# GpSimd's early order: zeroing the context values ahead of the first power, and asking for the output weights and later query weights once the context's value weights are there

## The chip, the cores and the metric

One Trainium2 chip, all eight of its cores. Each core computes one batch row of 256 tokens by 256 features and reads every weight itself from HBM; the cores exchange nothing. The metric is the device time of the slowest core in microseconds (us), the median over runs.

## The reference, cut to what matters

Two blocks, each a cross attention and a feed-forward layer, all with residuals. The change lies in the first attention (self attention and attention to a context of 64 rows, both with 16 heads of 128 in 8 groups). Its core:

```python
ln_out = _ln(hidden_states, ln_w, ln_b)
q = _fp8_linear_pertensor(ln_out, wq, wq_scale, q_in_scale).reshape(b, s, g, hpg, d)
q = _ln(q, qln_w, qln_b)
k = _fp8_linear_pertensor(ln_out, wk, wk_scale, k_in_scale).reshape(b, s, g, d)
k = _ln(k, kln_w, kln_b)
v = _fp8_linear_pertensor(ln_out, wv, wv_scale, v_in_scale).reshape(b, s, g, d)
core = _gqa(q, k, v).reshape(b, s, nh * d)
qx = _fp8_linear_pertensor(ln_out, wqx, wqx_scale, qx_in_scale).reshape(b, s, g, hpg, d)
qx = _ln(qx, qxln_w, qxln_b)
kvx = jnp.einsum('bsi,oi->bso', cond, w_kv_x)
kx, vx = jnp.split(kvx, 2, axis=-1)
...
xout = _gqa(qx, kx, vx).reshape(b, s, nh * d)
cat = jnp.concatenate([core, xout], axis=-1)
catq = _div_clamp_fp8(cat, proj_smooth)
return jnp.einsum('bsi,oi->bso', catq, wproj) * (proj_in_scale * proj_w_scale)
```

After it come a mixture of eight experts, a second cross attention with int8-like rounding and an adapter layer.

## The kernel before

Every engine has one instruction stream, written out by hand, with semaphores between the streams; nothing is scheduled by a tool. The first attention is one function per engine (`sync`, `gpsimd`, `scalar`, `vector`, `tensor`), the later layers are another set, whose early parts are put beside the heads of the attention, one step `n` at a time (`beside(n)`).

What is loaded, and by whom. GpSimd (POOL in the profile) asks for the key and value weights `w_kv` (four halves of 512 KB: k0, k1, v0, v1), the query weights `w_q` (eight groups of 512 KB, each holding the self and the context queries of two heads) and the output weights `w_out` (one transfer; the weights lie in HBM as 4-byte floats and `w_out` is kept as BF16, so 4 MB are read for 2 MB kept). SyncE (SP) asks for `x`, the parameters, the context, and the context's weights `w_kvx`: its key half (two transfers of 512 KB) at once, its value half (two more) after `w_v0` has landed:

```python
sp.wait_ge(w_v0_in, 16)
context_in(1, w_vx_in)
```

SP's next requests are those of the later layers: a gate, the experts' `late_up` (2304 KB) and `late_down` (1152 KB), and seven tensors of the second attention that count on one semaphore, `a1_in`; `late_bk` is the last of them. They wait for `freed`, which is the second count of `vx_done`, because they lie where the early tiles lay.

TensorE's order (PE in the profile) is fixed. It transposes `x` between two stretches of empty products that keep it busy (`keep_busy`, line 58), then keys half 0 (line 732 with `w_kv`), queries of group 0 (line 732 with `w_q`), keys half 1, context keys (745), values. At step n = -2 it does

```python
scores(0)
values(0, 1)
queries(1)
values(1, 1)
keys_transposed(1)
context_values(0)
queries(2)
context_values(1)
```

where `keys_transposed` is line 779 and `context_values` is line 762, which needs both value halves of `w_kvx`. Then `queries_transposed(1)` (line 815) follows, and from step 0 on a head per step; `queries(3)` stands at step 0, `queries(4)` at step 2, and each waits for its own `w_q`. `projected(0)`, the first use of `w_out`, is at step 3.

VectorE (DVE) computes the statistics of `x` (lines 466 to 471), normalises it (477), clips and rounds the scaled inputs to FP8 (483, 485) and splits them (499, 513) for the projections. At step 5 it stands before `weights_whole(0)` (line 1359), which waits for all of `a1_in`. ScalarE copies context values out of PSUM into `vx` (line 312), a tile that GpSimd has zeroed before: `vx` holds two blocks, of which only one half of the partitions is written.

GpSimd also computes every reciprocal root with a power (line 231). The first of these, for `x`, holds up VectorE's line 477. At step 4 it asks for `up_high` (line 1189, 2304 KB from `in_up` into the `w_q` tile).

Of the kernel before, what the change touches and what calls it, by code (L numbers as in the profile page):

```python
# [33 lines left out]
class Ticks:  # L34
# [5 lines left out]
    def tick(self, instruction):  # L40
        self.count += 1
        return instruction.then_inc(self.semaphore, 1)

    def settle(self):

        self.engine.wait_ge(self.semaphore, self.count)


def wait(engine, semaphore, value):

    if value > 0:
        engine.wait_ge(semaphore, value)
# [20 lines left out]
def attention_layer0(nc, sem, sb, early_sb, ps, P, work, w_q, xs_parts, x, ctxT, x1, x1_ready, ident, minus_half,  # L73
# [38 lines left out]
    vx = sb("vx", [2 * SC, TT, NG])  # L112
# [77 lines left out]
    def group_at(step, ahead):  # L190

        g, odd = divmod(step + ahead, 2)
        return g if not odd and 0 <= g < G else None
# [19 lines left out]
    def gpsimd(pool, beside):  # L213
        pool_ticks = Ticks(pool, pool_order)
        tick, settle = pool_ticks.tick, pool_ticks.settle


        def keys_or_values_in(which, half, loaded):
            nc.gpsimd.dma_start(w_kv[:, which, half].rearrange("p t n -> p (t n)"), P["w_kv"][which, half]
                                ).then_inc(loaded, 16)  # L220

        def queries_in(g):
            nc.gpsimd.dma_start(w_q[:, g].rearrange("p t n -> p (t n)"), P["w_q"][g]).then_inc(w_q_in[g], 16)

        def output_in():
            nc.gpsimd.dma_start(w_out[:].rearrange("p c n -> p (c n)"), P["w_out"]).then_inc(w_out_in, 16)

        def power(var, out, var_ready, value, ready):
            pool.wait_ge(var_ready, value)
            rows, columns = out.shape  # L230
            nc.gpsimd.tensor_tensor(out, var, minus_half[0:rows, 0:columns], ALU.pow).then_inc(ready, 1)  # L231

        def keys_power(half):
            power(k_var[:, half].rearrange("p t g -> p (t g)"), k_rstd[:, half].rearrange("p t g -> p (t g)"),
                  k_var_ready, half + 1, k_rstd_ready)

        def queries_power(g):
            wait(pool, q_norm0_ready, g)
            power(q_var[:].rearrange("p t j -> p (t j)"), q_rstd[:].rearrange("p t j -> p (t j)"),
                  q_var_ready, g + 1, q_rstd_ready)  # L240

        def queries_normalised(g):

            pool.wait_ge(q_shift_ready, g + 1)
            wait(pool, qT_done, 2 * g)
            for j in range(4):
                cols = slice(j * HD, (j + 1) * HD)
                last = nc.gpsimd.tensor_scalar(q_norm[:, 0, cols], q_raw[:, g % 2, 0, cols], q_rstd[:, 0, j:j + 1],  # L248
                                               q_shift[:, j:j + 1], ALU.mult, ALU.add)
            last.then_inc(q_norm0_ready, 1)  # L250

        nc.gpsimd.memset(minus_half[:], -0.5).then_inc(consts_ready, 1)
        tick(nc.gpsimd.memset(ident[:], 0.0))
        keys_or_values_in(0, 0, w_k0_in)
        settle()
        nc.gpsimd.affine_select(out=ident[:], in_=ident[:], compare_op=ALU.not_equal, fill=1.0, base=0,  # L256
                                pattern=[[-1, 128]], channel_multiplier=1).then_inc(consts_ready, 1)
        queries_in(0)
        keys_or_values_in(0, 1, w_k1_in)
        pool.wait_ge(consts_ready, 2)  # L260
        power(mv[:, :, 1], rstd[:], x_var_ready, 1, x_rstd_ready)
        keys_or_values_in(1, 0, w_v0_in)
        keys_or_values_in(1, 1, w_v1_in)
        for g in range(1, 4):
            queries_in(g)
        output_in()
        nc.gpsimd.memset(vx[:], 0.0).then_inc(blocks_zeroed, 1)
        keys_power(0)
        queries_power(0)
        power(kx_var[:], kx_rstd[:], kx_var_ready, 1, kx_rstd_ready)  # L270
        keys_power(1)
        for g in range(4, G):
            queries_in(g)
        for n in STEPS:
            if (g := group_at(n, 4)) is not None:
                queries_power(g)
            if (g := group_at(n, 4)) is not None:
                queries_normalised(g)
            beside(n)
# [436 lines left out]
    def tensor(pe, beside):  # L716
# [168 lines left out]
        for n in STEPS:  # L885
# [27 lines left out]
            beside(n)  # L913

    return Programs(sync=sync, gpsimd=gpsimd, scalar=scalar, vector=vector, tensor=tensor)


# [1184 lines left out]
```

## Time and profile before

| | |
|---|---|
| median of 3 runs | 188.6 us (188.54 to 188.96) |
| the profiled execution's own time | 188.57 us |
| its span on the slowest core (core 0) | 186.9 us, so 1.67 us lie around the span |
| spans of the other cores | 184.7 to 185.9 us |
| PE busy / DVE busy / ACT busy / POOL busy | 87% / 75% / 59% / 29% |
| mean granted TensorE clock, by core | 0.967 to 0.984 |

Times in rows are us from the start of the span. A share of busy time is an average over stages with different limits, so the stages are read one by one. The granted clock 1.0 is 2.4 GHz and 0.5 is 1.2 GHz. A DMA row gives the time from its request to its landing.

### The profile page before, as it was taken

Reading aid. Unit: us, or ns where it says so; the run is one execution under the profiler, and the core shown is the slowest. Engines: PE = TensorE matmul, PEld = TensorE weight load, DVE = VectorE, ACT = ScalarE, POOL = GpSimd, SP = SyncE. Lnnn points to the kernel's source line nnn. Section 1 sums busy time; section 2 is a strip of 40 time slices with the busy share of each in tenths; the row PEclk is TensorE's granted clock in tenths of the full one; section 3 lists DMA queues with packets and bytes.
Section 4 is the critical chain, followed back from the end, with each engine's and each line's share of the span. In section 5 each row is a group of like instructions: output and inputs, shape, how many; then the busy total and the mean of one; then the engine's idle time right before and its main releaser. Section 6 shows DMA issues by size and latency. Waiting matters only on the chain.

```text
span 186.9 us, 3521 instructions; the slowest of 8 cores (184.7 to 186.9 us)
## 1 busy us (share of the span) xinstructions
PE 163.1 (87%) x1096; PEld 143.1 (77%) x1096; DVE 141.0 (75%) x526; ACT 109.5 (59%) x334; POOL 53.5 (29%) x87
## 2 busy tenths in 40 slices
PE   4969869239999999999999999898999999888870
PEld 4968458117699999998998889797999987586660
DVE  2799988720488897999999989677797948588461
ACT  3175577303789897786889698762555554352310
POOL 5922607340084517060444400002030202000500
PEclk9999999855999999999999999999999999999999
DMA  4999999992049982760000000000000000000001
GB/s 91 248 326 308 314 206 183 224 331 108 4 171 341 314 245 57 256 250 4 0 2 0 4 0 0 5 0 2 0 4 0 0 0 4 0 0 4 0 2 58
DMA packets 6343, 18.99 MB, mean 102 GB/s; under 512 B 1772, under 2 KB 3380, under 8 KB 5812
## 3 DMA queue, kind: packets, MB, share of 16 engines
q0 software_dynamic: 2016, 10.75, 21.1%
q1 hardware_dynamic: 4308, 8.01, 13.8%
q8 instruction: 9, 0.15, 0.3%
q14 instruction: 10, 0.08, 0.1%
HBM read 20.59 MB, written 0.26 MB: 112 GB/s over the span
## 4 chain that ended last, share of the span: by engine, by line
PE 43%; DMA 20%; DVE 18%; ACT 11%; issue 4%; POOL 1%; DVEq 0%; SPq 0%; ACTq 0%; POOLq 0%
DMA a_w_kvx<-in_w_kvx 12%; PE ps L1774 7%; DMA a_w_kv<-in_w_kv 7%; PE ps L732 5%; PE ps L1789 4%; ACT a_p L369 3%; PE ps L762 3%; PE ps L856 3%; PE ps L829 2%; DVE a_q_stats L522 2%; ACT a_px L371 2%; DVE a_top L626 2%; PE ps L1825 2%; DVE work L618 2%; DMA x<-in_x 1%
## 5 line engine op out<-in xcount | busy, mean ns | idle before, releaser
L231 POOL TENSOR_TENSOR a_q_rstd<-a_q_var,minus_half 128x8 f32<-128x8 f32 x8 | 13.2, 1650 | 42.2 <-DVE a_q_var L526 42.2
L369 ACT ACTIVATE a_p<-ps,a_top 128x256 f32<-128x256 f32 x32 | 15.4, 481 | 12.2 <-DVE a_top L627 12.1
L829 PE MATMUL ps<-work 128*128 128x256 f32 x64 | 20.0, 395 | 1.1 <-DVE a_kxT L575 1.1
L58 PE MATMUL ps<-ident 128*128 128x128 f32 x120 | 17.7, 305 | 2.6 <-POOL ident L256 2.6
L58 PEld LDWEIGHTS ps<-ident 128*128 128x128 f32 x120 | 16.9, 220 | 3.1 <-POOL ident L256 2.6
L732 PE MATMUL ps<-w_q,xs_parts 128*128 128x256 f32 x128 | 18.9, 304 | 0.3 <-ACT work L361 0.3
L732 PEld LDWEIGHTS ps<-w_q,xs_parts 128*128 128x128 f32 x128 | 17.3, 204 | 1.7 <-issue 1.5
L1166 POOL TENSOR_TENSOR late_rstd<-late_mv,minus_half 128x1 f32<-128x1 f32 x6 | 3.5, 586 | 52.4 <-DVE late_mv L1427 52.4
L856 PE MATMUL ps<-a_pT,work 128*128 128x256 f32 x64 | 17.4, 394 | 1.1 <-ACT a_pxT L378 1.1
L1774 PE MATMUL ps<-w_q,xs_parts 128*128 128x256 f32 x100 | 17.0, 295 | 0.3 <-issue 0.3
L626 DVE TENSOR_REDUCE a_top<-ps 128x1 f32<-128x256 f32 x32 | 13.4, 418 | 4.4 <-PE ps L830 3.9
L522 DVE BATCH_NORM_STATS2 a_q_stats<-work 128x6 f32<-128x256 f32 x28 | 10.1, 419 | 8.3 <-ACT work L355 8.3
L248 POOL TENSOR_SCALAR work<-work,a_q_rstd,a_q_shift 128x128 f32<-128x128 f32 x28 | 14.6, 533 | 2.6 <-DVE a_q_shift L610 2.6
L1774 PEld LDWEIGHTS ps<-w_q,xs_parts 128*128 128x128 f32 x100 | 13.5, 189 | 1.3 <-issue 0.4
L385 ACT ACTIVATE a_y<-ps,a_inv_smooth 128x256 bf16<-128x256 f32 x32 | 13.7, 495 | 1.0 <-PE ps L858 1.0
L830 PEld LDWEIGHTS ps<-a_kxT,work 128*128 128x128 f32 x64 | 12.1, 190 | 1.7
L856 PEld LDWEIGHTS ps<-a_pT,work 128*128 128x128 f32 x64 | 10.9, 190 | 2.4 <-ACT a_pxT L378 1.5
L636 DVE TENSOR_SCALAR a_p<-a_p,a_total 128x256 f32<-128x256 f32 x32 | 11.3, 354 | 1.1
L762 PE MATMUL ps<-a_w_kvx,ctxT 128*128 128x512 f32 x8 | 5.6, 843 | 6.2 <-DMA a_w_kvx<-in_w_kvx 6.2
L1241 ACT ACTIVATE late_th<-ps,late_half 128x128 f32<-128x128 f32 x18 | 6.6, 368 | 7.3 <-PE ps L1774 5.4
L829 PEld LDWEIGHTS ps<-work 128*128 128x128 f32 x64 | 9.7, 192 | 1.3 <-ACT work L348 1.3
L1789 PE MATMUL ps<-late_down,late_hT 128*128 128x256 f32 x36 | 10.7, 384 | 0.0
(240 smaller groups left out, 418.2 us busy)
## 6 DMA issues: line engine op xcount, KB each, us to landing
w_q<-in_w_q POOLq DMA_DIRECT2D x8, 512.0 KB, 12.6
late_up<-in_up SPq DMA_DIRECT2D x1, 2304.0 KB, 12.9
w_q<-in_up POOLq DMA_DIRECT2D x1, 2304.0 KB, 11.0
a_w_kv<-in_w_kv POOLq DMA_DIRECT2D x4, 512.0 KB, 12.7
a_w_kvx<-in_w_kvx SPq DMA_DIRECT2D x4, 512.0 KB, 15.2
a_w_out<-in_w_out POOLq DMA_DIRECT2D x1, 2048.0 KB, 31.0
late_down<-in_down SPq DMA_DIRECT2D x1, 1152.0 KB, 15.4
late_w_kv<-in_a_wkv SPq DMA_DIRECT2D x1, 512.0 KB, 15.0
```

The lines of the kernel that those rows point to most:

```text
L58: nc.tensor.matmul(bank[:, 0:128], ident[:], ident[:], start=True, stop=True)
L231: nc.gpsimd.tensor_tensor(out, var, minus_half[0:rows, 0:columns], ALU.pow).then_inc(ready, 1)
L248: last = nc.gpsimd.tensor_scalar(q_norm[:, 0, cols], q_raw[:, g % 2, 0, cols], q_rstd[:, 0, j:j + 1], q_shift[:, j:j + 1], ALU.mult, ALU.add)
L369: nc.scalar.activation(p[:, s, t], ps_s[:, t, 0:S], ACT.Exp, bias=top[:, s, t, 0:1], accum_out=total[:, s, t, 0:1])
L385: last = nc.scalar.activation(y[:, i % 2, part * S:(part + 1) * S], ps_o[i][:, part, :], ACT.Copy, scale=inv_smooth[:, c:c + 1])
L522: tick(nc.vector.bn_stats(stats.rearrange("p a n -> p (a n)"), src.rearrange("p (a f) -> p f a", a=2)))
L626: nc.vector.tensor_reduce(top[:, s, t, 0:1], ps_s[:, t, 0:S], AX.X, ALU.max, negate=True)
L732: last = nc.tensor.matmul(out, part[:, kind, kt, rows], w[:, kt], start=kt + n == 0, stop=kt + n == KT)
L829: nc.tensor.matmul(ps_s[:, t, 0:S], qT[:, g % 2, 0, rows], kT[:, g, :], start=True, stop=True)
L856: nc.tensor.matmul(ps_o[i][:, 0, :], v[:, k, cols], pT[:, s, k, :], start=k == 0, stop=k == TT - 1)
L1774: last = nc.tensor.matmul(ps[:, up_bank(u), 0:2 * HID], rows_part[:, t, kt], up_part[:, kt], start=kt + n == 0, stop=kt + n == KT + len(pa ...
L1789: nc.tensor.matmul(ps[:, SUM_BANKS[t], 0:D], hT[:, s], down[:, e], start=u % NE == 0, stop=u % NE == NE - 1).then_inc(down_done, 1)
```

## The change

`vx` is zeroed ahead of the first power instead of after the early requests; `w_q` of group 3 and `w_out` are asked for later, behind a wait for both value halves of `w_kvx`, which stands after the second power of the keys and ahead of the requests for groups 4 to 7. No work is added or taken away.

```diff
         queries_in(0)
         keys_or_values_in(0, 1, w_k1_in)
+        nc.gpsimd.memset(vx[:], 0.0).then_inc(blocks_zeroed, 1)
         pool.wait_ge(consts_ready, 2)
         power(mv[:, :, 1], rstd[:], x_var_ready, 1, x_rstd_ready)
         keys_or_values_in(1, 0, w_v0_in)
         keys_or_values_in(1, 1, w_v1_in)
-        for g in range(1, 4):
+        for g in range(1, 3):
             queries_in(g)
-        output_in()
-        nc.gpsimd.memset(vx[:], 0.0).then_inc(blocks_zeroed, 1)
         keys_power(0)
         queries_power(0)
         power(kx_var[:], kx_rstd[:], kx_var_ready, 1, kx_rstd_ready)
         keys_power(1)
+
+        pool.wait_ge(w_vx_in, 32)
+        queries_in(3)
+        output_in()
         for g in range(4, G):
             queries_in(g)
```

On GpSimd, at the beginning of the program, around the power for `x` (`a_x_rstd`), the order changes so (+ is the changed kernel, - the one before):

```order
 L223 DMA w_q<-in_w_q 128x1024
 L219 DMA a_w_kv<-in_w_kv 128x1024
+L260 MEMSET a_vx 128x2048
 L231 TENSOR_TENSOR a_x_rstd<-a_x_mv,minus_half 128x2
 L219 DMA a_w_kv<-in_w_kv 128x1024 x2
-L223 DMA w_q<-in_w_q 128x1024 x3
-L226 DMA a_w_out<-in_w_out 128x8192
-L267 MEMSET a_vx 128x2048
+L223 DMA w_q<-in_w_q 128x1024 x2
```

The zeroing has moved up past the power and past seven requests, and two of those requests are gone from here.

On GpSimd, further down, between the powers for keys and context keys and the power for the queries of group 1 (`a_q_rstd`), the two requests come back:

```order
 L231 TENSOR_TENSOR a_q_rstd<-a_q_var,minus_half 128x8
 L231 TENSOR_TENSOR a_kx_rstd<-a_kx_var,minus_half 128x4
 L231 TENSOR_TENSOR a_k_rstd<-a_k_var,minus_half 128x8
+L223 DMA w_q<-in_w_q 128x1024
+L226 DMA a_w_out<-in_w_out 128x8192
 L223 DMA w_q<-in_w_q 128x1024 x4
```

They have moved past four powers, and now stand ahead of the four requests for groups 4 to 7 in GpSimd's DMA queue; SP's, PE's, DVE's and ACT's orders are as before.

## Rows read from the trace of the kernel before

**Rows 1.** The page: its head.
```profile
span 186.9 us, 3521 instructions; the slowest of 8 cores (184.7 to 186.9 us)
```

**Rows 2.** The chain that ended last, core 0: start, us, what.
```profile
18.53 21.53 DMA a_w_kvx<-in_w_kvx
```

**Rows 3.** PE on core 0: start, us, instruction, [idle before <- releaser].
```profile
32.95 1.09 PE L779 MATMUL ps<-ident,a_k_norm 128*128 128x128 f32 x8
40.20 3.75 PE L762 MATMUL ps<-a_w_kvx,ctxT 128*128 128x512 f32 x4 [6.15 <-DMA a_w_kvx<-in_w_kvx]
...
46.74 1.88 PE L762 MATMUL ps<-a_w_kvx,ctxT 128*128 128x512 f32 x4
48.46 1.04 PE L815 MATMUL ps<-ident,work 128*128 128x128 f32 x8
...
60.69 2.15 PE L732 MATMUL ps<-w_q,xs_parts 128*128 128x256 f32 x16
```

**Rows 4.** Windows of core 0: busy us by engine, PE clock, DMA share, GB/s.
```profile
40.00:45.00 5.00, 4.80 (x10) 2.77 (x11) 0.00 (x0) 1.00 (x2) 0.00 (x0) 0.50 0.71 239
...
50.00:55.00 5.00, 4.73 (x35) 4.36 (x35) 3.98 (x18) 4.45 (x14) 2.88 (x4) 1.00 0.23 71
```

**Rows 5.** PE on core 6, from 46 us on.
```profile
46.19 1.04 PE L815 MATMUL ps<-ident,work 128*128 128x128 f32 x8
```

**Rows 6.** GpSimd on core 0, in order of time.
```profile
3.02 0.54 POOL L219 DMA_DIRECT2D a_w_kv<-in_w_kv  x1
4.94 0.72 POOL L231 TENSOR_TENSOR a_x_rstd<-a_x_mv,minus_half 128x2 f32<-128x2 f32 x1 [1.39 <-DVE a_x_mv L471]
...
6.75 1.60 POOL L223 DMA_DIRECT2D w_q<-in_w_q  x3
...
8.82 1.88 POOL L267 MEMSET a_vx<- 128x2048 f32 x1
...
29.00 1.64 POOL L231 TENSOR_TENSOR a_k_rstd<-a_k_var,minus_half 128x8 f32<-128x8 f32 x1 [5.66 <-DVE a_k_var L526]
30.58 2.20 POOL L223 DMA_DIRECT2D w_q<-in_w_q  x4
...
73.25 0.63 POOL L1189 DMA_DIRECT2D w_q<-in_up  x1
```

**Rows 7.** DVE on core 0, in order of time.
```profile
5.70 0.73 DVE L477 TENSOR_SCALAR a_z<-x,a_x_mv,a_x_rstd 128x256 f32<-128x256 f32 x2
...
9.25 1.60 DVE L483 TENSOR_SCALAR a_clipped_in<-a_y_in 128x512 f16<-128x512 bf16 x1
...
11.48 0.29 DVE L483 TENSOR_SCALAR a_clipped_in<-a_y_in 128x512 f16<-128x512 bf16 x1
...
77.70 0.68 DVE L1359 TENSOR_REDUCE late_w_amax<-late_w_raw 128x2 f32<-128x512 f32 x1
```

**Rows 8.** PE on core 0 near the start.
```profile
7.42 1.06 PE L723 MATMUL ps<-ident,a_z 128*128 128x128 f32 x4
...
16.96 2.02 PE L732 MATMUL ps<-a_w_kv,xs_parts 128*128 128x512 f32 x8
```

**Rows 9.** DMA requests of core 0, six stretches: KB each, median us to landing.
```profile
a_w_kv<-in_w_kv POOLq DMA_DIRECT2D x1, 512.0 KB, 12.9
...
w_q<-in_w_q POOLq DMA_DIRECT2D x1, 512.0 KB, 17.4
...
w_q<-in_w_q POOLq DMA_DIRECT2D x2, 512.0 KB, 12.6
...
late_up<-in_up SPq DMA_DIRECT2D x1, 2304.0 KB, 12.9
...
late_bk<-in_a_bk SPq DMA_DIRECT2D x1, 1.0 KB, 15.3
...
w_q<-in_up POOLq DMA_DIRECT2D x1, 2304.0 KB, 11.0
```

**Rows 10.** SP's request for the last tensor of `a1_in`, core 0.
```profile
57.45 5.43 SPq L1116 DMA_DIRECT2D late_bk<-in_a_bk  x1
```

## The prediction

> **What bounds the kernel now.** I read the page first, then the spans of the cores, the chain that ended last, TensorE's order of time around the longest link of that chain, the windows with the clock, and last the DMA requests and the engines' early stretch. The longest link on the slowest core, whose span is 186.9 us [rows 1], is not work but one transfer: the value half of the context's weights is asked for when `w_v0` has landed and is 21.5 us under way, to 40.1 [rows 2]. TensorE has finished the key transposes at 34.04 and then stands for 6.15 us in front of `context_values(0)` [rows 3]. After the wait it is slow as well: the granted clock from 40 to 45 us is 0.50, the lower of the two levels, 1.2 GHz [rows 4], and the stretch from 40.20 to the transposes at 48.46 takes 8.26 us [rows 3]. The reader should see three things there: a late transfer, an engine with nothing else in its order, and the price of its coldness behind it.
>
> Which core counts? Core 6 starts the same transposes at 46.19 and has the shortest span, 184.7; core 0 starts them at 48.46 with 186.9 [rows 1, 3, 5]. The remainders are 138.5 and 138.4. So from line 815 on all cores run alike, and the end moves with the start of line 815.
>
> **The zeroing, moved up.** What it removes: VectorE's first clip takes 1.60 us, from 9.25 to 10.85, and the same instruction 0.29 later on [rows 7]; GpSimd's zeroing lasts from 8.82 to 10.70 [rows 6]. I read the missing 1.31 us as VectorE held up by the zeroing. The other end is that the first clip is slow for a reason of its own, and nothing is gained. I take 1.31, since the clip ends 0.15 after the zeroing. By the Trainium skill ("SBUF — State Buffer", "SBUF: two separate sides") a GpSimd instruction and a VectorE one in a two-port mode exclude each other for a whole instruction; the trace agrees, the clip ending 0.15 us behind the zeroing, and without such a rule the sum would be 1.0 us worse.
>
> What it costs: in its new place it starts when the request for `w_k1` is issued, 3.02 + 0.54 = 3.56, and ends at 5.44, so the power starts at 5.44 rather than 4.94 [rows 6]: 0.5 us later, or up to about 0.9 if small VectorE operations ahead of the power are held up too. The normalised `x` is there at 5.70 + 0.73 = 6.43 now, and TensorE comes to it only at 7.42, out of its empty products [rows 7, 8]. This cover of 0.99 us hides either value; without it, the delay would be paid in full. The requests behind the power (`v0`, `v1`, two groups of queries) are 0.5 later, behind a queue that still has `w_k1` to deliver, so nothing waits for that.
>
> How much of 1.31 arrives: `w_k1` lands at 3.02 + 12.9 = 15.92 [rows 6, 9], and TensorE is at its keys at 16.96 [rows 8]. So 1.04 can be used; I take **-1.0**, between 0 and -1.3.
>
> **The requests, moved down.** At 18.53, GpSimd's queue now still has `v1`, `q1`, `q2`, `q3` and `w_out` to bring. In the change only 1.5 MB of these (`v1`, `q1`, `q2`) stand beside the 1 MB wanted. A rate: `q3`, the third request of the row at 6.75, is asked for at about 7.8 and lands 17.4 later, at 25.2; the last query weights, asked for at about 32.2, land at 44.8 [rows 6, 9]. Between these 19.6 us bring `w_out` (4 MB read), the context's 1 MB and four groups (2 MB): 7 MB, 0.36 MB per us. So 2.5 MB take 7.0 us, and the value weights land at about 25.5; the worst is today's 40.1. TensorE wants them at 34.04 - 1.0 = 33.0. So the wait goes: **-6.15**. The clock does not fall then: four products of line 762 at full clock take 48.46 - 46.74 = 1.72 and the queries 2.15 [rows 3], so 1.72 + 2.15 + 1.72 = 5.59 instead of 8.26: **-2.7**. Sum so far -9.8 (0 if the landing stays).
>
> The new wait on GpSimd is behind the second power of the keys, which ends at 30.64 [rows 6], now 29.6; the weights are there at 25.5, so it costs nothing. Behind it are six requests (some 0.55 each [rows 6], 3.3 us, to 32.9) and then the power of group 1's queries, for line 815 at 38.7, 5.8 us later. Each us of a landing after 29.6 would move that power toward line 815.
>
> **What is late next.** The DMA queue is empty from about 25.5 to 29.6, and these 4 us are not given back. GpSimd then asks for 0.5 + 4 + 2 = 6.5 MB, 18.2 us at 0.36, to 47.8. SP's requests for the later layers follow `context_values(1)`: now at 46.74 + 1.88 = 48.62 [rows 3], to an idle queue; then at 38.8, with 9.0 us of GpSimd's transfers unfinished. Their last, `late_bk`, lands at 57.45 + 15.3 = 72.75 [rows 9, 10], 24.1 after 48.62, with some 3.9 us of DMA idleness in it (share 0.23 over five us [rows 4]). VectorE needs all of them at 77.70 [rows 7], then at 67.9. With the 9.0 us ahead and the idleness filled: 38.8 + 24.1 - 3.9 + 9.0 = 68.0, so 0.1 late. But GpSimd asks for `up_high` at 73.25 [rows 6], now half a us after that landing, then at 63.4, 4.6 us before it. `up_high` alone takes 11.0 us [rows 9]. If it yields, VectorE waits 0.1; if both share evenly, 4.6 us become 9.2 and it waits **+4.8**; if it goes first, 11.1. No row shows the two together; I take the even share, as the middle. VectorE's order stands still then, and with it the scores of the next head, so the wait is paid in full.
>
> **Sum.** -1.0 - 6.15 - 2.7 + 4.8 = -5.0. The profiled execution took 188.57, the median is 188.6, so both give 183.6 us.
>
> **Rivals.** *Nothing comes late*: the later weights arrive in time since the 4 MB are read faster or `up_high` yields: 188.6 - 9.8 = 178.8. For it: 0.1 us without `up_high`. Against it: the idle 4 us.
>
> *TensorE waits for the queries of group 4*: it wants them at 60.69 - 9.8 = 50.9 [rows 3]; `q3`, `w_out` and `q4`, 5 MB, are through at 29.6 + 14.0 = 43.6 undisturbed. But `late_up`, asked for at about 39.8, takes 12.9 alone [rows 9], to 52.7; if its long rows take turns with the short ones of `q4`, and 2.4 us of `w_out` come in between, `q4` lands at up to 55.1: a wait of 1.8 to 4.2 us, and the fall of the clock behind it again, up to 2.7. The later weights then have their time. 188.6 - 9.8 + 4.2 + 2.7 = 185.7, at least 180.6. Against it: two tiny transfers with many rows go ahead of `late_up` in SP's queue.
>
> *Slower*: `up_high` and the four query groups go ahead of the short rows of `a1_in`, row for row, so that VectorE waits 11.1 us: 178.8 + 11.1 = 189.9. It decides once `a1_in` lands 10 us after VectorE wants it, at 77.9. For it: up to 4.6 us of 1 KB and 2 KB rows are left when 18 KB rows arrive. Against it: GpSimd's four query groups are as short-rowed, and are done by then if SP's long `late_up` does not hold them. The Trainium skill ("DMA: Bandwidth & Descriptors", "Queues, rings and completion order") has each DMA engine alternate between its queues packet by packet, which would favour the queue with the long rows, and so this rival; no run here shows it for these two transfers.
>
> *The landing stays* at 40.1, whatever else is queued: 188.6, no change. Against it: 4.5 MB of what is in flight go away.
>
> **How the numbers follow.** Chances: the forecast (a VectorE wait of 1 to 9 us) 0.45, nothing late 0.20, the queries of group 4 late 0.20, slower 0.08, the landing stays 0.07. A measurement of this kernel tells 0.2% from no change, since its three runs lie within 0.42 us. Faster 0.85, same 0.07, slower 0.08. The range takes in the first three cases with their bounds, and reaches from 178.5 (no wait at all) to 188.5; the forecast's own is 179.8 to 187.8.
>
> **What would show it.** Right: the first clip at 0.3 us; the context value weights landed by 28 us; no wait in front of line 762, with the clock at 1.00 there; line 815 at about 38.7 on every core; line 1359 behind a wait for a DMA of some 5 us. Wrong: a wait in front of line 732 at about 51 us, line 1359 without a wait, or line 762 still waiting.

## The result and the profile after

The changed kernel takes **193.01 us** (191.81 to 193.62, four runs); the kernel before took 188.78 beside it. The ratio is **1.0217**, with a 95% interval of 1.0163 to 1.0270: 2.2% slower, where 183.6 was forecast. All line numbers behind the edit are 3 higher than before (762 is 765, 815 is 818, 1359 is 1362).

The page of the changed kernel (core 4): its head, then three of the rows of 40 slices.

```profile
span 191.9 us, 3521 instructions; the slowest of 8 cores (188.3 to 191.9 us)
...
PEclk9999999999999997555999999999999999999998
DMA  4999709899899999800000000000000000000001
GB/s 91 288 315 312 277 12 188 106 152 198 249 370 313 337 347 212 99 8 0 3 0 2 3 0 0 2 3 0 2 0 3 0 0 3 0 0 3 0 2 56
```

The clock, which fell at 40 us before [rows 4], now falls at about 80, and the DMA rows have an empty slice around 25 us and none between 30 and 80. TensorE's order of time on core 4 (start, us, instruction, idle before it) tells both halves of the story:

```profile
32.43 1.98 PE L765 MATMUL ps<-a_w_kvx,ctxT 128*128 128x512 f32 x4
...
36.17 1.88 PE L765 MATMUL ps<-a_w_kvx,ctxT 128*128 128x512 f32 x4
38.02 1.09 PE L818 MATMUL ps<-ident,work 128*128 128x128 f32 x8
...
50.10 2.15 PE L735 MATMUL ps<-w_q,xs_parts 128*128 128x256 f32 x16
...
62.08 0.60 PE L832 MATMUL ps<-work 128*128 128x256 f32 x2
...
65.68 1.04 PE L818 MATMUL ps<-ident,work 128*128 128x128 f32 x8
...
70.08 2.15 PE L735 MATMUL ps<-w_q,xs_parts 128*128 128x256 f32 x16
85.32 1.19 PE L832 MATMUL ps<-work 128*128 128x256 f32 x2 [13.10 <-ACT a_px L374]
...
92.20 1.04 PE L818 MATMUL ps<-ident,work 128*128 128x128 f32 x8
```

The context's values no longer wait, and the transposes of line 818 start at 38.02 on core 4, where core 0, the slowest before, started them at 48.46 [rows 3]: 10.4 us are won between the two slowest cores (47.0 and 38.3 are the means of the eight). Then TensorE stands for 13.10 us at 72 to 85. From line 818 to the end of the span it was 186.9 - 48.46 = 138.4 before; it is 191.9 - 38.02 = 153.9 now: 15.5 us are lost. The wait is 13.1 of them. Behind it the stretch from 85.32 to 92.20 takes 6.88 us, and the same work at full clock, from line 832 at 62.08 to line 818 at 65.68, takes 3.60: the cold clock costs 3.3. The two are 16.4, 0.9 more than the loss; the kernel before has small waits of TensorE on core 4 at 49.70, 86.88 and 101.16 us, 0.98 in all, that the changed one does not have.

What TensorE waits for comes from VectorE by way of ScalarE. Two rows of VectorE on core 4:

```profile
8.95 0.29 DVE L486 TENSOR_SCALAR a_clipped_in<-a_y_in 128x512 f16<-128x512 bf16 x1
...
82.01 0.69 DVE L1362 TENSOR_REDUCE late_w_amax<-late_w_raw 128x2 f32<-128x512 f32 x1 [14.81 <-DMA late_bk<-in_a_bk]
```

The first clip takes 0.29 us instead of 1.60 [rows 7]. At line 1362 VectorE waits **14.81 us** for the last tensor of `a1_in`; on the eight cores it waits 11.3 to 14.8, 13.3 in the mean, and before it did not wait there at all [rows 7]. The chain that ended last names the same transfer, and the DMA requests (KB each, us from request to landing) give the others:

```profile
56.84 25.15 DMA late_bk<-in_a_bk
```
```profile
late_up<-in_up SPq DMA_DIRECT2D x1, 2304.0 KB, 23.1
w_q<-in_up POOLq DMA_DIRECT2D x1, 2304.0 KB, 15.5
...
late_w_kv<-in_a_wkv SPq DMA_DIRECT2D x1, 512.0 KB, 34.7
...
late_gate_w<-in_gate_w SPq DMA_DIRECT2D x1, 8.0 KB, 12.6
late_gate_b<-in_gate_b SPq DMA_DIRECT2D x1, 4.0 KB, 14.7
```

`late_up` took 12.9 before, `up_high` (`w_q<-in_up`) 11.0, `late_bk` 15.3 [rows 9], and the two small tensors of the gate 2.4 and 5.9. GpSimd's requests on core 4:

```profile
3.53 1.83 POOL L260 MEMSET a_vx<- 128x2048 f32 x1
...
28.99 0.60 POOL L223 DMA_DIRECT2D w_q<-in_w_q  x1
29.58 0.55 POOL L226 DMA_DIRECT2D a_w_out<-in_w_out  x1
30.10 2.17 POOL L223 DMA_DIRECT2D w_q<-in_w_q  x4
...
62.66 0.63 POOL L1192 DMA_DIRECT2D w_q<-in_up  x1
```

No wait stands ahead of 28.99: the added wait is free. Windows of core 4 (busy us by engine, PE clock, DMA share, GB/s) show why the weights are late all the same:

```profile
25.00:30.00 5.00, 4.07 (x27) 3.82 (x28) 4.14 (x15) 2.66 (x11) 2.60 (x3) 1.00 0.00 0
30.00:50.00 20.00, 19.82 (x125) 16.11 (x124) 16.10 (x63) 16.42 (x47) 12.03 (x29) 1.00 0.99 181
...
80.00:85.00 5.00, 0.00 (x0) 0.00 (x0) 2.85 (x12) 0.68 (x4) 0.08 (x1) 0.50 0.22 37
```

For 5 us nothing is moved; then the queues are full, at 181 GB/s. How the two queues share is in the packet counts of four stretches of core 4 (43 to 45, 46 to 51, 53 to 59, 68 to 76 us; q0 carries GpSimd's requests, q1 SyncE's; packets, MB, share of 16 engines):

```profile
q0 software_dynamic: 25, 0.41, 119.2%
q1 hardware_dynamic: 25, 0.00, 1.7%
...
q0 software_dynamic: 321, 1.12, 73.9%
q1 hardware_dynamic: 321, 0.01, 9.6%
...
q1 hardware_dynamic: 98, 1.81, 87.7%
q0 software_dynamic: 98, 0.34, 17.5%
...
q0 software_dynamic: 115, 1.95, 81.1%
q1 hardware_dynamic: 169, 0.25, 19.3%
```

25 to 25, 321 to 321, 98 to 98: **one packet of one queue, then one of the other, whatever their sizes** (on the other seven cores the counts of these stretches differ by at most 5). From 43 to 45 us SyncE moves 25 rows of the gate (32 bytes each) against 25 rows of `w_out` of 16 KB; from 53 to 59 its long rows of `late_up` hold the short rows of the queries, and have 87.7% of the time against 17.5%. Who has long rows wins the time. The last stretch is the one that counts. From 64 to 66 us, while no row of `up_high` is there yet, 435 of SyncE's short rows go through; from 68 to 72 it is 65 rows of `up_high` (18 KB) to 69 of SyncE's (1.5 KB). The counts of 68 to 76 part because the rows of `up_high` run out from 74 on. So for some 8 us, 67 to 75, the rows of `a1_in` wait for `up_high` one by one. This is the rule that the prediction named from the Trainium skill ("DMA: Bandwidth & Descriptors", "Queues, rings and completion order"): each DMA engine goes round its queues packet by packet; the trace agrees, with the equal counts.

### The profile page after: what moved, and what is told of

Its sections match the earlier page's. It is cut to its first block, busy times and chain, and to the rows that moved or that the text cites. A ratio compares the mean times of both kernels' runs of the same rounds, so it can differ in the third digit from the quotient of the medians.

```text
span 191.9 us, 3521 instructions; the slowest of 8 cores (188.3 to 191.9 us)
## 1 busy us (share of the span) xinstructions
PE 162.8 (85%) x1096; PEld 142.7 (74%) x1096; DVE 140.0 (73%) x526; ACT 109.8 (57%) x334; POOL 53.5 (28%) x87
## 4 chain that ended last, share of the span: by engine, by line
PE 38%; DVE 19%; DMA 15%; ACT 11%; SPq 10%; issue 4%; POOL 2%; DVEq 0%; ACTq 0%; POOLq 0%
DMA late_bk<-in_a_bk 13%; SPq L1119 8%; PE ps L1777 7%; PE ps L1792 4%; ACT a_p L372 3%; PE ps L735 2%; PE ps L859 2%; PE ps L832 2%; ACT a_px L374 2%; PE ps L1828 2%; PE ps L765 2%; DMA x<-in_x 2%; PE ps L872 1%; DVE a_k_stats L525 1%; PE ps L1846 1%
## 5 line engine op out<-in xcount | busy, mean ns | idle before, releaser
L832 PE MATMUL ps<-work 128*128 128x256 f32 x64 | 21.2, 414 | 14.2 <-ACT a_px L374 13.1
L231 POOL TENSOR_TENSOR a_q_rstd<-a_q_var,minus_half 128x8 f32<-128x8 f32 x8 | 13.3, 1658 | 47.7 <-DVE a_q_var L529 47.7
L832 PEld LDWEIGHTS ps<-work 128*128 128x128 f32 x64 | 10.2, 200 | 14.6 <-issue 13.3
L58 PE MATMUL ps<-ident 128*128 128x128 f32 x120 | 17.0, 298 | 2.6 <-POOL ident L256 2.6
L859 PE MATMUL ps<-a_pT,work 128*128 128x256 f32 x64 | 18.3, 410 | 0.4 <-ACT a_pxT L381 0.4
L58 PEld LDWEIGHTS ps<-ident 128*128 128x128 f32 x120 | 16.2, 214 | 3.1 <-POOL ident L256 2.6
L735 PE MATMUL ps<-w_q,xs_parts 128*128 128x256 f32 x128 | 17.5, 289 | 0.1
L1777 PE MATMUL ps<-w_q,xs_parts 128*128 128x256 f32 x100 | 17.0, 295 | 0.3 <-issue 0.3
L735 PEld LDWEIGHTS ps<-w_q,xs_parts 128*128 128x128 f32 x128 | 15.9, 190 | 1.3 <-issue 0.8
L1777 PEld LDWEIGHTS ps<-w_q,xs_parts 128*128 128x128 f32 x100 | 13.6, 189 | 1.3 <-issue 0.4
L388 ACT ACTIVATE a_y<-ps,a_inv_smooth 128x256 bf16<-128x256 f32 x32 | 13.7, 495 | 1.0 <-PE ps L861 1.0
L1362 DVE TENSOR_REDUCE late_w_amax<-late_w_raw 128x2 f32<-128x512 f32 x2 | 1.4, 683 | 14.8 <-DMA late_bk<-in_a_bk 14.8
L639 DVE TENSOR_SCALAR a_p<-a_p,a_total 128x256 f32<-128x256 f32 x32 | 11.3, 354 | 1.1
L833 PE MATMUL ps<-a_kxT,work 128*128 128x64 f32 x64 | 11.0, 255 | 0.0
L846 PE MATMUL ps<-ident,a_p 128*128 128x128 f32 x64 | 10.1, 283 | 0.9 <-ACT a_pxT L381 0.9
L861 PEld LDWEIGHTS ps<-a_pxT,a_vx 128*128 128x128 f32 x64 | 10.2, 200 | 0.9
## 6 DMA issues: line engine op xcount, KB each, us to landing
w_q<-in_up POOLq DMA_DIRECT2D x1, 2304.0 KB, 15.5
a_w_kv<-in_w_kv POOLq DMA_DIRECT2D x4, 512.0 KB, 11.1
```

The lines of the kernel that those rows point to most:

```text
L58: nc.tensor.matmul(bank[:, 0:128], ident[:], ident[:], start=True, stop=True)
L388: last = nc.scalar.activation(y[:, i % 2, part * S:(part + 1) * S], ps_o[i][:, part, :], ACT.Copy, scale=inv_smooth[:, c:c + 1])
L735: last = nc.tensor.matmul(out, part[:, kind, kt, rows], w[:, kt], start=kt + n == 0, stop=kt + n == KT)
L832: nc.tensor.matmul(ps_s[:, t, 0:S], qT[:, g % 2, 0, rows], kT[:, g, :], start=True, stop=True)
L833: nc.tensor.matmul(ps_s[:, t, S:S + SC], qT[:, g % 2, 1, rows], kxT[:, g % HALF_G, g // HALF_G], start=True, stop=True).then_inc(scores_do ...
L859: nc.tensor.matmul(ps_o[i][:, 0, :], v[:, k, cols], pT[:, s, k, :], start=k == 0, stop=k == TT - 1)
```

## Experiments

Theory A, *turns*: everything starts some 10 us earlier at SyncE, GpSimd's 6.5 MB start late, the two queues take turns packet for packet, `up_high` above all against the short rows of `a1_in`, and VectorE, which works in order, turns the late landing into lost time. Theory B, *the empty queue*: the 5 empty us and the bunch behind them move all landings, and `up_high` is of no matter. Theory C: the moved instructions cost something themselves. The ratios are to runs of the kernel before on the same chip; its medians there were 189.1 to 189.4.

**The zeroing alone.** In the kernel before, only the line of the zeroing moves to its new place, ahead of the power and of six requests.

```diff
         keys_or_values_in(0, 1, w_k1_in)
+        nc.gpsimd.memset(vx[:], 0.0).then_inc(blocks_zeroed, 1)
         pool.wait_ge(consts_ready, 2)
...
         output_in()
-        nc.gpsimd.memset(vx[:], 0.0).then_inc(blocks_zeroed, 1)
```

> The kernel before with the zeroing alone moved up; the requests stay where they were. All theories that lay the loss on the requests: the value half of the context's weights still lands at about 40 us and still bounds TensorE, so the first clip falls from 1.60 to 0.3 us, the wait in front of the context's values grows by about 1 us, and the time stays at 188.6 (188.0 to 189.2). The theory that the moved zeroing itself costs: 189.5 or more.

189.26 us, ratio **0.9998** (0.9978 to 1.0018). TensorE, core 4:

```profile
39.14 3.75 PE L762 MATMUL ps<-a_w_kvx,ctxT 128*128 128x512 f32 x4 [6.50 <-DMA a_w_kvx<-in_w_kvx]
```

What is won at the front is waited off in front of the context's values, as all but theory C said: on core 4 the wait was 3.21 us before, and in the mean of the eight cores it goes from 4.5 to 7.4, by 2.9 where 1 was expected. Alone, this half is worth nothing.

**The requests alone.** The changed kernel with the zeroing back in its old place:

```diff
-        nc.gpsimd.memset(vx[:], 0.0).then_inc(blocks_zeroed, 1)
         pool.wait_ge(consts_ready, 2)
...
         for g in range(1, 3):
             queries_in(g)
+        nc.gpsimd.memset(vx[:], 0.0).then_inc(blocks_zeroed, 1)
```

> The changed kernel with the zeroing back in its old place; only the requests are moved. The theory that the late weights cost it: no wait in front of the context's values, VectorE waits 13 to 16 us for a1_in, and the time is that of the changed kernel, 192 to 194.5. The theory that the zeroing costs: 188 or less.

**197.21 us**, ratio 1.0419 (1.0367 to 1.0471), 4.2 us slower than the changed kernel (3.8 by the two ratios): neither theory. GpSimd, VectorE and TensorE on core 6:

```profile
8.11 1.85 POOL L266 MEMSET a_vx<- 128x2048 f32 x1
```
```profile
7.20 2.82 DVE L456 TENSOR_SCALAR a_inv_smooth<-a_params 128x32 f32<-128x32 f32 x1
```
```profile
13.72 3.75 PE L735 MATMUL ps<-a_w_kv,xs_parts 128*128 128x512 f32 x8 [3.34 <-DVE xs_parts L516]
```

With two requests gone from ahead of it, the zeroing comes 0.7 us earlier than in the kernel before (8.82 [rows 6]) and meets other instructions: a VectorE operation on 32 columns lasts until 10.02, where the zeroing ends at 9.96 (line 456 takes 0.17 us in the changed kernel); its neighbours of lines 454 and 457 end with it. TensorE is at its first keys at 13.72 instead of 11.43, and cold: 3.75 us for the eight products instead of 2.11. By the Trainium skill ("SBUF — State Buffer", "SBUF: two separate sides") a GpSimd instruction and a VectorE one of certain modes shut each other out for a whole instruction, the one that starts first going first; the 0.06 us between the two ends agree, the starts do not: VectorE's row starts at 7.20, 0.9 us ahead of the zeroing's, and is held all the same. VectorE still waits 10.0 to 14.1 us at line 1362. So the early zeroing is worth nothing without the requests, and the requests without it cost 4.2 us more. More than half of that is not new: in the kernel before, TensorE comes to its first keys at 13.0 to 13.7 us too, cold on five of the eight cores. Its second key transposes start at 31.6 us in the changed kernel, 33.9 in the kernel before and 34.9 here, in the means of the cores. Of these 3.3 us the kernel before loses 2.3 as well, hidden ahead of its wait for the context's values. Theory C falls, in its sign.

**`up_high` later.** In the changed kernel:

```diff
-    UP_HIGH_STEP, UP_LOW_STEPS = 4, range(9, 9 + NE)
+    UP_HIGH_STEP, UP_LOW_STEPS = 6, range(9, 9 + NE)
```

> The changed kernel, and up_high asked for at step 6 instead of step 4, some 20 us later. The theory of turns (the 18 KB rows of up_high go between the short rows of a1_in and take about 10 of the 14.8 us): VectorE's wait falls to 4 to 6 us and TensorE's cold stretch behind it shrinks, 180 to 185. The theory that the empty queue at 25 to 30 us and the 6.5 MB bunched behind it move every landing, with up_high of no matter: the wait stays at 11 us or more, 189 to 193.

187.63 us, ratio 0.9884 (0.9837 to 0.9931). VectorE waits 0.9 to 8.5 us, in the mean 5.4 instead of 13.3. The worst core (3):

```profile
77.03 0.69 DVE L1362 TENSOR_REDUCE late_w_amax<-late_w_raw 128x2 f32<-128x512 f32 x1 [8.51 <-DMA late_bk<-in_a_bk]
```

`up_high` is now asked for at 78 to 84 us, behind the landing of `a1_in`. 7.9 of 13.3 us are `up_high`, as long as its rows took turns with the short ones in the trace above; that it is of no matter is out. But 5.4 are left where the forecast had 0.1. The time, 2.6 us over the expected range, follows the slowest core, and the cores differ by up to 7.6 us in this wait.

**The attention layer's weights first.** On SyncE's queue the loop over `a1_in` is put ahead of that over the gate, up and down:

```diff
+        for dst, src in ((w_raw[:, 0], by_rows("a1_wq")), (w_raw[:, 1], by_rows("a1_wp")), (w_kv[:], by_rows("a1_wkv")),
...
+            sp.dma_start(dst, src).then_inc(a1_in, 16)
         for dst, src in ((gate_w[:], by_rows("gate_w")), (gate_b[:], P["gate_b"].partition_broadcast(128)),
...
             sp.dma_start(dst, src).then_inc(moe_in, 16)
-        for dst, src in ((w_raw[:, 0], by_rows("a1_wq")), (w_raw[:, 1], by_rows("a1_wp")), (w_kv[:], by_rows("a1_wkv")),
...
-            sp.dma_start(dst, src).then_inc(a1_in, 16)
```

> The changed kernel, and on SyncE's queue the attention layer's weights (a1_in) are asked for ahead of the gate, up and down; nothing else moves. The theory of turns: a1_in lands before 66 us, VectorE doesn't wait, and the whole gain of the front is kept: 178 to 180.5. The theory that the bunch of 6.5 MB holds everything on the queue back: a1_in still lands 3 us or more late, 183 or more. The theory that the loss has another cause than this wait: about 193.

**182.59 us**, ratio 0.9645 (0.9608 to 0.9681). VectorE has no wait at line 1362 on any core. What keeps it above 180.5 is on the slowest core (1), whose queries of group 4 are late:

```profile
53.09 3.35 PE L735 MATMUL ps<-w_q,xs_parts 128*128 128x256 f32 x16 [2.09 <-DMA w_q<-in_w_q]
```

2.1 us of wait and 1.2 of cold clock (3.35 instead of 2.15). Same bytes, same requests of GpSimd, another order on one queue: 10.4 us faster than the changed kernel. The loss was this wait.

**The control.** The same order of SyncE's queue in the kernel before.

> The kernel before with SyncE's queue in the order of the run above (a1_in ahead of the gate, up and down) and nothing of the change. The theory of turns: there VectorE waits for none of these weights, so the order is worth nothing, 188.3 to 189.5. If the order were good for the time in itself, by some other way than this wait: 187.5 or less, and then it isn't what mends the change.

189.21 us, ratio 0.9997 (0.9979 to 1.0015). The order is worth nothing by itself; it mends the change.

**Earlier requests.** In the changed kernel the second power of the keys goes behind the first two requests:

```diff
-        keys_power(1)
-
         pool.wait_ge(w_vx_in, 32)
         queries_in(3)
         output_in()
+        keys_power(1)
         for g in range(4, G):
             queries_in(g)
```

> The changed kernel with the wait and the requests of q3 and w_out ahead of the second power of the keys, so that they are asked for as soon as the context's value weights are there, at about 25 us instead of 29. The theory of turns: everything behind them starts some 4 us sooner, more rows of a1_in are through before up_high starts, and each such us counts once or twice: VectorE waits 6 to 11 us, 184 to 189. The theory that the empty queue is the cause: the wait is 3 us or less, 181 or less. The theory that it is of no matter: 192 or more.

191.66 us, ratio 1.0130 (1.0096 to 1.0165): in none of the three ranges, since the cores part. (The profiled execution is the fastest of the five, 190.10.) GpSimd on core 6, then VectorE on cores 1 and 6:

```profile
26.02 0.60 POOL L223 DMA_DIRECT2D w_q<-in_w_q  x1 [3.77 <-DMA a_w_kvx<-in_w_kvx]
```
```profile
70.12 0.69 DVE L1361 TENSOR_REDUCE late_w_amax<-late_w_raw 128x2 f32<-128x512 f32 x1 [1.86 <-DMA late_bk<-in_a_bk]
...
79.19 0.69 DVE L1361 TENSOR_REDUCE late_w_amax<-late_w_raw 128x2 f32<-128x512 f32 x1 [11.43 <-DMA late_bk<-in_a_bk]
```

The requests go out at 24.8 to 26.1 on the eight cores instead of 29.0 to 29.6, 3.8 us sooner in the mean. VectorE's wait falls to 6.9 us in the mean, by 6.4, but it is 1.9 on one core and 11.4 on another, and the slowest core sets the time. On both of these cores the rows of `up_high` set in between 68 and 70 us. Core 1 has its last row of `a1_in` by 70.1; core 6, where `late_up` landed at 60.1 instead of 58.6, has not, and from 72 to 74 only 26 of SyncE's rows go through beside 36 of `up_high`. So a lag of 1.5 us ahead of these rows is one of 9 behind them.

**Both of these.** `a1_in` first and the earlier requests.

> Both edits: a1_in first on SyncE's queue and q3 and w_out asked for at 25 us. The theory of turns: neither a1_in nor group 4's queries are late, TensorE has no wait for a DMA behind 20 us, the clock is above 0.99 on all cores: 178 to 180 on the device. The rival, that the earlier start of w_out takes from the keys or the queries of group 3: a wait of TensorE for a DMA between 25 and 45 us, and 182 or more.

**179.31 us**, ratio **0.9459** (0.9426 to 0.9492): the fastest kernel of this study, 5.4% below the one before. VectorE on the slowest core (6) and the clock of its page:

```profile
68.10 0.68 DVE L1361 TENSOR_REDUCE late_w_amax<-late_w_raw 128x2 f32<-128x512 f32 x1
```
```profile
PEclk9999999999999999999999999999999999999998
```

No wait at line 1361, no fall of the clock (0.989 to 0.998 on the cores); the cores lie between 176.4 and 177.7 us, and TensorE waits for no DMA behind 20 us on any of them. The queries of group 4 start without a wait, on core 6 so:

```profile
51.08 2.15 PE L734 MATMUL ps<-w_q,xs_parts 128*128 128x256 f32 x16
```

The rival of late queries did not come.

**VectorE's work later.** In the changed kernel, with no transfer touched:

```diff
-    WHOLE_STEPS, DIAGONAL_STEP, OWN_STEP, TRANSPOSE_STEP, COPY_STEP = (5, 6), 7, 8, NH + 1, NH + 2
+    WHOLE_STEPS, DIAGONAL_STEP, OWN_STEP, TRANSPOSE_STEP, COPY_STEP = (7, 8), 9, 10, NH + 1, NH + 2
```

> The changed kernel with all its transfers as they are, and VectorE's work on the attention layer's weights two steps later (steps 7 and 8 instead of 5 and 6; the diagonals and the router's products behind it at 9 and 10). The theory that VectorE, which works in order, turns the late landing into lost time: a1_in lands at 81 us as before, VectorE comes to it at about 87, and nothing waits: 178.5 to 182. The theory that the crowded DMA queues cost the heads something beside this wait: 185 or more though VectorE doesn't wait.

186.06 us, ratio 0.9830 (0.9796 to 0.9864). I took a step for 10 us; it is 5 (two heads to a group of queries, and the groups come 10 us apart), so VectorE comes to the weights at 77 to 80, not 87, and still waits 1.2 to 3.8. Core 2:

```profile
82.36 0.69 DVE L1362 TENSOR_REDUCE late_w_amax<-late_w_raw 128x2 f32<-128x512 f32 x1 [3.59 <-DMA late_bk<-in_a_bk]
```

The landing has hardly moved, 82.4 at the latest, and 7 us come back from the place of the wait alone. So it is VectorE's order that turns lateness into time. Core 2 also waits 1.0 us for the queries of group 0 and 0.5 for those of group 4.

**The gate behind.** In the changed kernel SyncE's order is up, down, `a1_in`, gate:

```diff
-        for dst, src in ((gate_w[:], by_rows("gate_w")), (gate_b[:], P["gate_b"].partition_broadcast(128)),
-                         (up[:].rearrange("p e t n -> p (e t n)"), P["up"]),
+        for dst, src in ((up[:].rearrange("p e t n -> p (e t n)"), P["up"]),
...
+        for dst, src in ((gate_w[:], by_rows("gate_w")), (gate_b[:], P["gate_b"].partition_broadcast(128))):
+            sp.dma_start(dst, src).then_inc(moe_in, 16)
```

> The changed kernel with SyncE's order up, down, a1_in, gate: the gate's 32-byte rows, of which only one goes through between two 16 KB rows of w_out, no longer stand ahead of up. The theory of turns: up starts at 41 instead of 52 us, w_out and the queries of group 4 get every second turn and are late instead: TensorE waits 3 to 8 us in front of the queries of group 4 at 50 us, VectorE's wait for a_in falls under 8 us, 184 to 190. The theory that it's the number of bytes in the queues that counts, not the order of turns: no wait of TensorE and the same 192 to 194.

191.26 us, ratio 1.0099 (1.0072 to 1.0125), 1.3 above the expected range. TensorE on core 4:

```profile
60.75 3.78 PE L735 MATMUL ps<-w_q,xs_parts 128*128 128x256 f32 x16 [9.54 <-DMA w_q<-in_w_q]
```

Without the gate's 32-byte rows ahead of it, `late_up` takes turns with `w_out` at once (61 rows to 51 from 44 to 52 us on core 4), and the queries of group 4 are late: a wait of 6.8 to 9.8 us, more than the 3 to 8 expected, and VectorE then waits no more. The prediction's second rival is real; the gate's tiny rows had kept it off.

**Earlier requests and `up_high` later.** The edits of the sixth and the third run together.

> The changed kernel with q3 and w_out asked for at 25 us and up_high at step 6, SyncE's order as it was. Apart, the first edit took VectorE's wait from 13.4 us (mean of the cores) to 6.9, the second to 5.5. If the wait of 14 us is the sum of two independent pieces (the empty queue, up_high's turns): nothing is left of it, at most 2 us, 178.5 to 181.5. If both edits relieve the same piece: 4 us or more are left, 184 or more.

183.77 us, ratio 0.9687 (0.9642 to 0.9733), and the wait is 2.6 us in the mean, 4.9 on the slowest core (4):

```profile
72.64 0.69 DVE L1361 TENSOR_REDUCE late_w_amax<-late_w_raw 128x2 f32<-128x512 f32 x1 [4.89 <-DMA late_bk<-in_a_bk]
```

Between the two answers, which says that the pieces overlap. Mean waits of VectorE, us:

| q3 and `w_out` | `up_high` at step 4 | at step 6 |
|---|---|---|
| requests at about 29 us | 13.3 | 5.4 |
| requests at about 25.5 us | 6.9 | 2.6 |

The same earlier start, by 3.8 and 3.9 us, is worth 2.8 us without `up_high` in the way and 6.4 with it. Each of these is the mean of one execution, whose cores differ by up to 9.6 us, so the factor is rough. The direction fits the two cores of the sixth run: an earlier start also leaves fewer rows of `a1_in` for `up_high` to hold. Both theories hold a part: the empty queue makes the weights late, and `up_high` more than doubles it.

**Group 4's queries ahead of `w_out`,** in the fastest version:

```diff
         pool.wait_ge(w_vx_in, 32)
-        queries_in(3)
+        for g in range(3, 5):
+            queries_in(g)
         output_in()
         keys_power(1)
-        for g in range(4, G):
+        for g in range(5, G):
             queries_in(g)
```

> The fastest version so far (a1_in first, q3 and w_out asked for at 25 us, 179.31) with the queries of group 4 asked for ahead of w_out. Where TensorE's waits of 0.7 and 1.1 us for group 4 on two cores set the time: 178.2 to 179.1. The rival, that w_out then comes too late for the first output product at 55 us: a wait there and 180 or more.

179.39 us, ratio 0.9482 (0.9453 to 0.9512), the same as without. No core waits for group 4 or for `w_out`: both answers missed. The question was misread from the seventh run: the 0.7 and 1.1 us are waits for the queries of group 0, at 14.43 on core 5 and 14.69 on core 6, and for group 4 nothing waited there either. The run shows only that `w_out` can stand behind 512 KB more.

## Why the prediction was wrong

1. **The zeroing, -1.0: right in kind, small in size.** The first clip is 0.29 us, and the normalised input is still covered. The second key transposes start 1.3 us earlier on core 0, from whose rows the term was taken, but 2.0 to 2.9 earlier on the other cores. And the term was taken as independent of the other edit: it is worth nothing alone and 4.2 us in the changed kernel, of which some 2.3 had been there before too, hidden by the wait for the context's values; the rest fits what the second run shows, a zeroing that meets other VectorE instructions at its old place.
2. **The requests, -6.15 and -2.7: right.** Nothing is left to land at 25 us (forecast 25.5), TensorE doesn't wait at line 765, its clock is 1.00 there, and line 818 starts at 38.0 to 38.6 on all cores (forecast 38.7). The fastest version, where no late weight is waited for, takes 179.3 us; the prediction's own sum for that case was 178.8. That the two agree to about 0.5 us is in part luck, with the first term too small on seven cores and line 818 forecast from the slowest one.
3. **The new wait on GpSimd, 0: right,** no wait in front of 28.99.
4. **What is late next, +4.8: wrong; this is the step that failed.** VectorE waits 13.3 us in the mean and 14.8 on the slowest core, and 13.1 of these reach TensorE there. Three parts were too small:
   - *The landing without `up_high`, "0.1 late"*: measured 5.4. The prediction had GpSimd's 6.5 MB through in 18.2 us at 0.36 MB per us. From 30 to 50 us the row shows 181 GB/s, 3.6 MB in 20 us; with the 2 MB that `w_out` is read beyond what it writes, 5.6 MB, 0.28 per us. At that rate 6.5 MB take 23 us, 5 more than forecast, the size of what is left without `up_high`. (The forecast's 0.36 was high already for its own stretch: from 25.2 to 44.8 us the kernel before wrote 4.46 MB, 6.5 with the rest of `w_out`, 0.33 per us.) The turns don't make the rate low: from 33 to 38 us, before SyncE asks for anything, the eight cores write 108 to 138 GB/s at a DMA share of 0.84 to 1.05. Why `w_out` is that slow was not tried. Nor did GpSimd's transfers end before SyncE's began: the gate's tiny rows, asked for at 38, landed at 50.7 and 53.2, `late_up` moved only from 51 on, where its turn had been forecast for 47.8, and some of GpSimd's queries landed behind 57.
   - *`up_high` "sharing evenly", 4.7 of the 4.8*: measured 7.9. The shares are even in packets, not in time, and a packet of `up_high` is 18 KB against 1 or 2. The prediction took "the even share, as the middle", because "No row shows the two together"; the packet rule was at hand, and the rival that it favours had been given 8 in 100.
   - *The clock behind the wait*: 3.3 us, left out of the forecast's sum, though the prediction had priced just this fall, 2.7 us, at line 762.
5. **The rivals.** The slower one came true in place and mechanism: `a1_in` lands at 79.1 to 82.0 us on all cores, past the 77.9 from which it was to decide. Its 11.1 us were exceeded since the landing was late already without `up_high`. Late queries of group 4 hardly happened (line 735 starts at 50.10 with no wait on core 4; two cores wait 0.2 and 0.4), but core 0 of the third run, whose queues are the same up to there, waits 2.1 us for them, 2.1 came with `a1_in` first and 9.5 with the gate behind. "Nothing late" is what the fastest version shows. The landing did not stay.

Of the 15.5 us lost behind line 818, the wait and the cold clock are seen in the profile, and four edits that have nothing else in common take them away in whole or in part: another order on SyncE's queue, another step of `up_high`, an earlier start, a later use. Not taken apart are the mean of 2.6 us that the tenth run leaves, and why `late_up` lands 1.5 us apart on two cores of the sixth run.

## What to carry to other kernels

When a long transfer is moved to mend a wait, list what stands behind it on every queue, with the row length of each, and the first instruction that waits for it: the two DMA queues shared by packets here, so the transfer of short rows was the late one, and the engines that work in order paid nearly its whole lateness (13.1 of 14.8 us) and then a cold TensorE. The cheapest cure was not on the queue that was changed: put the first-needed tensor first on the other. Small edits at the front are not additive; try them apart and together.

## What the runs showed of the hardware

- Two DMA queues with work go packet for packet: 25 to 25, 321 to 321, 98 to 98, whether the rows are 32 bytes (0.01 MB in 321) against 3.5 KB (1.12 MB in 321), or 18.5 KB (1.81 MB in 98) against 3.5 KB. In such turns 1.5 KB rows fell from 435 in 2 us to 69 in 4 us when 18 KB rows came in on the other queue. The many tiny rows of a small tensor can also hold a long one behind them on their own queue for some 10 us (8 KB of the gate landed after 12.6 us instead of 2.4), which here protected the queries.
- Beside a zeroing of 128x2048 on GpSimd (1.85 us) a VectorE operation on 32 columns took 2.82 us instead of 0.17; it started 0.9 us before the zeroing and ended 0.06 behind it.
- The same program spread widely over the cores once a wait hung on two queues in competition: 1.9 to 11.4 us for the same transfer in one run.
